# Gathering two groups of rows ahead in the expert stage of a graph-attention and mixture-of-experts kernel

## What was changed

The gather of a group's rows now runs two groups ahead in program order: `gather(0)` and `gather(1)` come before the loads of the second expert's weights, and inside the loop `scatter(g)` comes first and `gather(g + 2)` second. SyncE loads one more list at the end, and GpSimd waits for the last gather. In the route phase, a chunk's normalised rows are stored ahead of its lists, not behind them.

```diff
--- before.py
+++ after.py
@@ -1368,6 +1368,11 @@
 
             def send_lists(c):
                 b = c % 2
+                sp.wait_ge(xn_ready, C * (c + 1))
+                if c:
+                    sp.wait_ge(xn_stored, 16 * len(NODE_PARTS) * c)
+                for part in NODE_PARTS:
+                    sp.dma_start(chunk(normed, c)[part], xn[b][part]).then_inc(xn_stored, 16)
                 sp.wait_ge(list_ready, c + 1)
                 if c:
                     sp.wait_ge(list_sent, 16 * NX * c)
@@ -1376,11 +1381,6 @@
                 for e in range(NX):
                     sp.dma_start(order[:, bass.ds(firsts[e], LIST)].rearrange("k (a b) -> a k b", b=P),
                                  lists[b][e * WINDOWS:(e + 1) * WINDOWS]).then_inc(list_sent, 16)
-                sp.wait_ge(xn_ready, C * (c + 1))
-                if c:
-                    sp.wait_ge(xn_stored, 16 * len(NODE_PARTS) * c)
-                for part in NODE_PARTS:
-                    sp.dma_start(chunk(normed, c)[part], xn[b][part]).then_inc(xn_stored, 16)
 
             for pair in range(ROUND // 2):
                 sources(pair, 0)
@@ -1480,6 +1480,7 @@
 
                 _, end, _ = tiles_of(sp, NX - 1)
                 load_order(end, 0)
+                load_order(sp.snap(end + 1), 0)
 
         @block.tensor
         def _(pe):
@@ -1669,11 +1670,12 @@
             def groups(e):
                 first, end, _ = tiles_of(pool, e)
                 with pool.Fori(first, end) as g:
-                    gather(pool.snap(g + 1))
                     scatter(g)
+                    gather(pool.snap(g + 2))
                 return end
 
             gather(0)
+            gather(1)
             load(1)
             with pool.Fori(0, NX - 2) as e:
                 load(e + 2)
@@ -1683,6 +1685,7 @@
             scatter(end)
             for h in range(HALF):
                 pool.wait_ge(stored[h], end * 16 + 16)
+                pool.wait_ge(row_loaded[h], end * 16 + 32)
 
 
 def combine_phase(nc, m, y2, out):
```

## The computation

```python
x = x + _L0_gnn_ref(_layernorm(x), edge_index, ...)
# the expert layer, on xt = _layernorm(x), 6250 x 256
top_p, top_idx = jax.lax.top_k(jax.nn.softmax(xt @ Wr + br), 2)
weights = top_p / top_p.sum(axis=-1, keepdims=True)
xn = (xt - mu) * jax.lax.rsqrt(var + LN_EPS)
xe = xn[None] * ln_g[:, None, :] + ln_b[:, None, :]
h = gelu(einsum('end,edh->enh', xe, W1) + b1[:, None, :])      # 8 experts, 256 -> 1024
y = einsum('enh,ehd->end', h, W2) + b2[:, None, :]             # 1024 -> 256
out = (weights[:, :, None] * y[the two chosen]).sum(axis=1)
x = x + out
```

## Baseline

| what | before |
|---|---|
| time, median of 3 runs | 3078.05 us (3075.85 to 3078.27) |
| the profiled execution: its own time, its span | 3082.42 us, 3080.8 us |
| expert stage, first gather to last results | about 2264 to 3004 us of the span |
| TensorE busy 2300 to 2400 us, 2800 to 2900 us | 87.72 us, 98.28 us |
| idle of TensorE ahead of L1490 (transposes), until a gather landed | 81.9 us, 8 times |
| groups inside an expert, from one `yrow` to the next | 11.95 us |
| `yrow` to `yrow` over the first group of the second expert | 2363.80 to 2390.52, 26.72 us |
| TensorE idle from the end of layer 1 of that group | 10.48 us, to 2382.41 |
| SyncE's issue of the list of group 1 | 2269.45 us |
| raw weights of the second expert landed | 2277.44 us |
| last lists issued, last rows issued (route phase) | 2250.77, 2254.31 us |

### One profiled run, no edit

How to read it: one execution, slowest core, us unless ns; L and a number is a source line. 1 busy time by engine, 2 the same in 40 slices (tenths; PEclk the granted TensorE clock), 3 DMA queues, 4 the chain that set the end, 5 groups by cost and what they waited for, 6 DMA issues and landing times. The chain is left out here.

```text
span 3080.8 us, 45868 instructions
## 1 busy us (share of the span) xinstructions
PE 2054.7 (67%) x12634; PEld 1764.9 (57%) x12635; DVE 1909.5 (62%) x5050; ACT 877.6 (28%) x2255; POOL 1771.6 (58%) x1833
## 2 busy tenths in 40 slices
PE   3865666666666657566666665766548898899980
PEld 2744444544454445454455554555448898899980
DVE  7556666666675567675668576776645555555645
ACT  1321122121132223222223232322224444444530
POOL 1036777777777777777777777777323233333320
PEclk7977788788888878878788877776769999999995
DMA  1543444444444444444545454445332122212118
GB/s 55 165 123 96 109 108 108 109 107 109 108 123 108 109 121 109 114 125 108 131 109 131 109 131 123 122 126 131 76 111 65 49 59 64 64 50 60 43 38 249
DMA packets 193874, 320.06 MB, mean 104 GB/s; under 512 B 79093, under 2 KB 125754, under 8 KB 193808
## 3 DMA queue, kind: packets, MB, share of 16 engines
q0 software_dynamic: 90256, 255.49, 30.3%
q1 hardware_dynamic: 93972, 55.20, 7.2%
q10 hardware_dynamic: 9580, 8.64, 0.9%
HBM read 278.09 MB, written 40.27 MB: 103 GB/s over the span
## 5 line engine op out<-in xcount | busy, mean ns | idle before, releaser
L794 POOL DMA_INDIRECT rows_all<-proj_table,idx x1568 | 1510.3, 963 | 670.1 <-issue 665.2
L843 PE MATMUL banks<-weighed,onehot 128*128 128x264 f32 x3136 | 1028.0, 484 | 604.0 <-DVE weighed L969 603.8
L843 PEld LDWEIGHTS banks<-weighed,onehot 128*128 128x128 f32 x3136 | 704.1, 236 | 763.0 <-issue 630.1
L1284 ACT ACTIVATE banks<-score,neg_bound 128x32 f32<-128x32 f32 x392 | 114.1, 291 | 1321.9 <-DVE score L962 1321.8
L969 DVE TENSOR_TENSOR weighed<-rows_all,banks 128x1024 f32<-128x1024 f32 x392 | 474.2, 1210 | 0.9 <-ACT banks L1284 0.9
L959 DVE TENSOR_TENSOR raw_score<-rows_all,target 128x32 f32<-128x32 f32 x392 | 74.8, 191 | 577.8 <-DMA rows_all<-proj_table,idx 553.8
L1547 ACT ACTIVATE hid<-banks,params 128x256 f32<-128x256 f32 x416 | 197.6, 477 | 346.7 <-PE banks L1502 346.7
L935 DVE TENSOR_TENSOR onehot<-banks,key_tab 128x512 f32<-128x512 f32 x397 | 270.5, 682 | 0.0
L1596 DVE TENSOR_TENSOR hidl<-hid,hidh 128x256 fp32r<-128x256 f32 x416 | 169.8, 424 | 155.6 <-ACT hidh L1541 155.1
L1502 PE MATMUL banks<-f_xth,w1h 128*128 128x256 f32 x832 | 239.1, 287 | 17.4 <-ACT hid L1547 11.8
L1651 POOL DMA_INDIRECT xrow<-normed_rows,comes_from x106 | 109.3, 1031 | 240.3 <-PE banks L1490 130.1
(11 more groups left out here) (285 smaller groups left out, 2928.0 us busy)
## 6 DMA issues: line engine op xcount, KB each, us to landing
rows_all<-proj_table,idx POOLq DMA_INDIRECT x1568
rows_all<-in_L_ffn_W_dram POOLq DMA_DIRECT2D x14, 1024.0 KB, 6.7
c_y<-results_by_token SPq DMA_DIRECT2D x10, 1120.0 KB
proj_table<-trow SPq DMA_DIRECT2D x10, 577.5 KB
xin<-in_x_dram SPq DMA_DIRECT2D x10, 560.0 KB
skip_rows<-srow SPq DMA_DIRECT2D x10, 560.0 KB
r_skin<-skip_rows SPq DMA_DIRECT2D x10, 560.0 KB
r_xin<-in_x_dram SPq DMA_DIRECT2D x10, 560.0 KB
```

Of the source, the lines that this page charges most:

```text
L794: nc.gpsimd.indirect_dma_start(rows[u][:, i, :], None, table, bass.IndirectOffsetOnAxis(ap=idx[pair][:, col:col + 1], axis=0)).then_inc(ga ...
L843: mm = nc.tensor.matmul(acc_bank[u // 2 % 2][:, 0:ROW], onehot[u][:, i, :], weighed[:, k * SET + i, :], start=(u % 2 == 0 and i == 0), sto ...
L1284: nc.scalar.activation(factor[u % 2], score[k][:], ACT.Exp, bias=m["neg_bound"][:]).then_inc(factor_ready[k], 1)
```

## A guess before measuring

TensorE was taken as nearly full inside an expert, but waiting in first groups behind weight loads. Five experts' 12 us, less 2 in the first, plus 1 in the route phase, gave 11 us: 3067 us, range 3048 to 3077.

## Timing with the edit

The edit hardly moved the run time (-0.45%).

| | time, median (runs) | ratio to the kernel before, 95% interval |
|---|---|---|
| before, same sessions | 3076.95 us (3075.62 to 3078.27) | |
| changed | 3063.17 us (3061.46 to 3063.91) | 0.9955 [0.9940, 0.9971] |

The change saves 13.8 us, under half a percent; the interval of the ratio, 9 to 18 us, leaves out 1, so the kernel is faster. The profiled execution of the changed kernel took 3063.91 us with a span of 3062.3 us. The two profiled spans differ by more than that, 18.5 us: the profiled execution of before, at 3082.42 us, was itself about 5 us over its median. So the two traces are compared by stretches that begin at a common point, not by their ends. `yrow` holds the results of a group, and `f_xtl` is the last piece of a group's normalised rows, which layer 1 waits for.

The account below looks back on a forecast made before the run.

Parts of the forecast that it names:

- TensorE's wait for the rows goes: First group of the six weight-loading experts: rows are already there, so TensorE's 10.48 us wait behind the loads goes.
- The scatter gets the gather's old slot and lands 5.1 us after its start; VectorE follows with 3.6 us: First group, directly behind the weight loads: scatter lands at 2382.4, layer 1 starts about 2386.0, 4.4 us earlier.
- best case: First group of five experts: scatter lands in its usual 3.2 us, each gains 6.3 us, about 3047 us.
- The clock falls in the new wait, and the next layer 1 pays 2 us: After layer 2 TensorE idles; layer 1 of the next group, not old transposes and layer 2, pays about 2 us.
- 2.4 us for each of five experts, 12 us: Five weight-loading experts after the first: layer 1 4.4 us earlier, about 2 us paid to the clock, 2.4 us left each.
- The first expert: the late loads take the whole gain there and 2 us more: First expert: loads wait for the second gather, start some 7 us later; whole gain lost, and 2 us more.
- Storing the rows ahead of the lists saves 1 us: End of the route phase: storing rows ahead of the last lists saves 1 us.

## Afterwards

### Why the prediction was right, with two terms mis-sized

The main cause of the measured gain of 13.8 us: in the first group of the second to sixth expert the gather of the next rows no longer stands behind the weight loads on GpSimd, which takes away a wait of TensorE of about 10.7 us and the slow clock behind it. The first group of an expert that loads nothing takes 14.2 us; these took 27.1 us on average and now take 21.6 us, because the scatter has taken the gather's place and TensorE now waits about 7.5 us for it. The slow clock that follows adds 2.5 us to the second group, so only 3.0 us are left for each, 15.0 us in five. That the gather's move is the cause is shown by making it alone, without the reordering in the route phase: 11.4 us less than before. That the scatter behind the loads holds the rest is shown by moving it too: with it ahead of the loads the kernel took 3006.3 us, 57 us less again. Outside these five experts the first expert lost 4.6 us, and the new order of stores at the end of the route phase gave 3.1 us.

- **TensorE's wait for the rows goes.** Right: 61.5 us in six experts before, nothing after.
- **The scatter gets the gather's old slot and lands 5.1 us after its start; VectorE follows with 3.6 us.** Right: 4.8 us (2373.49 to 2378.30) and 3.3 us (to 2381.62). That was the step to get right: a scatter that stood behind a gather had held VectorE for 3.2 us. The prediction's best case, with these 3.2 us and a gain of 6.3 us an expert, left out the 2 us for the clock that its own sum has. The Trainium skill, in "DMA: Bandwidth & Descriptors", section "Two DMAs through the same engine are not ordered", says that within one queue of one DMA engine descriptors start in order, though they are pipelined. The trace is in keeping with it: this scatter, started 0.9 us after the last load was issued, held VectorE for 4.8 us. But the DMA engines were also busy for 0.95 of the time there, and no run tells whether the queue's order or the full engines held the scatter.
- **The clock falls in the new wait, and the next layer 1 pays 2 us.** Right, and slightly low: the next group takes 13.8 to 15.0 us, 14.5 on average, where 11.95 is usual, so 2.5 us. In the second expert the granted clock was 0.50, 1.2 GHz, in the end of the wait and in four microseconds after it. The Trainium skill's "TensorE: Matmul & The Clock Gate", section "What's actually happening", has 1.2 GHz as the state of an idle array and 2.4 GHz as that of a busy one, which this trace bears out.
- **2.4 us for each of five experts, 12 us.** The measured mean is 3.0 us, 15.0 us in sum. The second expert itself gains 2.04 us; the sum took the other four to be like it, and they gain 2.0 to 4.7 us. The third gains most. Before, its loads had started 9.2 us after the last results, where the others' started 8.1 us after them, and its first group took 28.4 us; in the changed kernel they start after 8.1 us there too. Why they had started late is open. The second groups, 13.8 to 15.0 us, also differ between runs of one order: with the gather's move alone the third expert's took 14.7 us, not 13.8.
- **The first expert: the late loads take the whole gain there and 2 us more.** The first mis-sized term. The loads' weights were in use 6.8 us later, as forecast ("some 7 us"), but the gain that this expert has to set against that is only 2.1 us, not 5. It lost 4.6 us. With the loads alone put back ahead of the second gather the kernel took 3056.5 us, 6.6 us less than the changed one.
- **Storing the rows ahead of the lists saves 1 us.** The second mis-sized term: 3.1 us. The issue of the rows, 0.8 us, accounts for the forecast; what it left out is that SyncE then waits for what it issued last: 3.1 us for rows, 0.9 us for lists. Alone, this part took the kernel to 3072.9 us, 3.9 us less than before (0.6 to 6.2).

The sum was 12 - 2 + 1 = 11 us and the traces give 15.0 - 4.6 + 3.1 = 13.5 us. That it came so near is in part luck: three terms were off by 3.0, 2.6 and 2.1 us, and the first expert's error, of the other sign, cancels most of one of the others. The predicted 3067 us starts from a median of 3078.05 us; the measured 3063.2 us lies 13.8 us under a median that came out 1.1 us lower in the later runs.

### What to carry to other kernels

When one engine issues several kinds of transfers in program order, list all of them that stand behind a bulky load, with the time at which each is next needed. Moving one ahead only hands the slot to the next: here the move of the gather alone gave 15 us in five experts, and the move of the scatter as well gave 49 us more in the same ones. And look at the first turn of such a loop by itself, since what is pulled ahead for all turns also stands in front of the first load of all.

### What the runs showed of the hardware

A small scatter that started 0.9 us after the last of six loads (2 MB of weights) on the same engine's queue held its consumer for 4.8 us, against 3.2 us for one that followed a gather. With the scatter ahead of the loads, the gather behind them took 5.4 us to land, against a median of 2.9 us for all gathers, and nobody waited for it: the same loads, at 243 GB/s, left TensorE at 8.00 of 8.00 us busy. Whether the queue's order or the full DMA engines hold such a transfer is not shown. A wait of 7.2 to 7.8 us cost TensorE another 1.9 to 3.1 us by its clock in the group that followed. At the end of a phase the store of the last rows was waited for 3.1 us, and that of the lists 0.9 us.
